# Graph attention on one core: probabilities divided and split before the moves between partitions, moves of 128 KB from two queues

## The edit

The row sums are inverted row chunk by row chunk as soon as an exponential is done, ScalarE multiplies the probabilities by them in place, and VectorE turns the result. High and low parts are made from the turned blocks, before the moves, in one tile (`blocks`) that holds both. The moves then carry both parts, 128 KB each, straight into the tile that TensorE reads; eight are issued by SyncE and eight by ScalarE (all sixteen by SyncE for the graph before the last). TensorE waits for the moves themselves, and VectorE adds the output to the residual without a factor. The nodes of the graph are reordered on the way in (`order`, for the transposed x and the adjacency), so that an output chunk is made of quadrants. ScalarE and VectorE split the four chunks of the next queries first and the next x after them, where they alternated. The diff, cut to its core:

```diff
-        q_t = split_pair("q_t")
+        def both_parts(name):
+            return sb(name, [P, 2 * C * D], F32R)
+        def parts(t):
+            return tuple(t[:, C * D * h:C * D * h + C * D].rearrange("p (c d) -> p c d", c=C) for h in range(2))
+        def in_blocks(t):
+            return t[:].rearrange("p (t h k i j) -> p t h k (i j)", t=S, h=2, i=R, k=R)
+        q_both = both_parts("q_both")
+        q_t = parts(q_both)
         v = [split_pair(f"v{k}") for k in range(2)]
-        p_t = split_pair("p_t")
+        p_both = both_parts("p_both")
+        p_t = in_blocks(p_both)
+        p_t_last = in_blocks(q_both)
...
-        blocks = sb("blocks", [P, S, R, R, Q])
-        p_raw = sb("p_raw", [P, S, R, R, Q])
+        blocks = sb("blocks", [P, S, 2, R, R, Q])
+        to_move = blocks[:].rearrange("p s h k i j -> p s h k (i j)")
+        blocks_r = blocks.bitcast(F32R)
...
-            def move_blocks(b, first=False, quadrants=range(S)):
-                sp.wait_ge(turned, STEPS * b + STEPS)
-                if not first:
-                    sp.wait_ge(pt_lo, STEPS * b)
+            def move_blocks(b, to=p_t, quadrants=range(S)):
+                sp.wait_ge(pt_lo, STEPS * b + STEPS)
                 for s in quadrants:
                     for t in range(S):
-                        sp.dma_start(p_raw[Q * s:Q * s + Q, t], blocks[Q * t:Q * t + Q, s]).then_inc(moved, 16)
+                        sp.dma_start(to[Q * s:Q * s + Q, t].bitcast(F32), to_move[Q * t:Q * t + Q, s]).then_inc(moved, 16)
...
-                move_blocks(b)
+                move_blocks(b, quadrants=sync_quadrants)
...
-            move_blocks(B - 3)
+            move_blocks(B - 3, quadrants=sync_quadrants)
             next_adj(B - 3)
             store_and_load(B - 3, 1)
             next_adj(B - 2)
             move_blocks(B - 2)
             store_and_load(B - 2, 0)
-            move_blocks(B - 1, quadrants=sync_quadrants)
+            move_blocks(B - 1, to=p_t_last, quadrants=sync_quadrants)
...
-            def attend(b, par, half, p_pair, i):
-                (p_hi, p_lo), (v_hi_part, v_lo_part) = p_pair, v[par]
-                pe.wait_ge(pt_lo, STEPS * b + i + 1)
+            def attend(b, par, half, p_parts, i):
+                v_hi_part, v_lo_part = v[par]
                 for j in range(R):
-                    pe.matmul(half[i][:], p_hi[:, i, cols(j)], v_hi_part[:, j, :], start=(j == 0), stop=False)
-                    pe.matmul(half[i][:], p_hi[:, i, cols(j)], v_lo_part[:, j, :], start=False, stop=False)
-                    done = pe.matmul(half[i][:], p_lo[:, i, cols(j)], v_hi_part[:, j, :], start=False, stop=(j == R - 1))
+                    p_hi, p_lo = p_parts[:, i, 0, j, :], p_parts[:, i, 1, j, :]
+                    pe.matmul(half[i][:], p_hi, v_hi_part[:, j, :], start=(j == 0), stop=False)
+                    pe.matmul(half[i][:], p_hi, v_lo_part[:, j, :], start=False, stop=False)
+                    done = pe.matmul(half[i][:], p_lo, v_hi_part[:, j, :], start=False, stop=(j == R - 1))
                 done.then_inc(o_ps, 1)
...
                 pe.wait_ge(q_lo, STEPS * b + 2 * STEPS)
+                pe.wait_ge(moved, MOVES * b + MOVES)
                 for i in range(R):
                     attend(b, par, right, p_t, i)
...
             values(B - 1, 1, left, chunks=late)
+            pe.wait_ge(moved, MOVES * (B - 1))
             for i in range(R):
                 pe.wait_ge(v_lo, STEPS * (B - 1) + i + 1)
                 attend(B - 2, 0, left, p_t, i)
             pe.wait_ge(v_lo, STEPS * (B - 1) + STEPS)
+            pe.wait_ge(moved, MOVES * (B - 1) + END_MOVES)
+            pe.wait_ge(moved_scalar, END_MOVES)
             for i in range(R):
                 pe.wait_ge(exp_done, STEPS * (B - 1) + i + 1)
-                attend(B - 1, 1, right, q_t, i)
+                attend(B - 1, 1, right, p_t_last, i)
         @block.scalar
...
+            def weights(b, par, i):
+                act.wait_ge(inv_ready, STEPS * b + i + 1)
+                act.activation(probs[:, i, :], probs[:, i, :], ACT.Copy, scale=row_inv[:, par, i:i + 1]).then_inc(weighted, 1)
+            def move_blocks(b):
+                act.wait_ge(pt_lo, STEPS * b + STEPS)
+                for s in scalar_quadrants:
+                    for t in range(S):
+                        act.dma_start(p_t[Q * s:Q * s + Q, t].bitcast(F32), to_move[Q * t:Q * t + Q, s]).then_inc(moved, 16)
...
-            def high_pt(b, i, p_pair, last=False):
-                if last:
-                    act.wait_ge(moved, MOVES * b + END_MOVES)
-                    act.wait_ge(moved_scalar, END_MOVES)
-                else:
-                    act.wait_ge(moved, MOVES * b + MOVES)
-                high(p_pair[0][:, i, :].rearrange("p (k s j) -> p s k j", k=R, s=S), p_raw[:, :, i, :, :], pt_hi)
+            def high_pt(b, i):
+                act.wait_ge(turned, STEPS * b + i + 1)
+                high(blocks_r[:, :, 0, :, i, :], blocks[:, :, 1, :, i, :], pt_hi)
...
             def graph(b, par, first=False):
                 exponential(b, par, 0, left)
+                weights(b, par, 0)
                 exponential(b, par, 1, left)
+                weights(b, par, 1)
+                exponential(b, par, 2, left)
+                weights(b, par, 2)
+                high_pt(b, 0)
+                exponential(b, par, 3, left)
+                weights(b, par, 3)
+                for i in range(1, R):
+                    high_pt(b, i)
+                move_blocks(b)
                 if not first:
                     normalise(b - 1, 1 - par)
-                exponential(b, par, 2, left)
-                exponential(b, par, 3, left)
                 act.wait_ge(s_ps, STEPS * b + STEPS)
                 act.wait_ge(xt_loaded, 16 * b + 48)
                 for e in range(C):
-                    high_xt(par, e)
                     high_q(b + 1, e, right)
-                for i in range(R):
-                    high_pt(b, i, p_t)
+                for c in range(C):
+                    high_xt(par, c)
+                for i in range(R):
                     high_v(b + 1, 1 - par, i, left)
...
             for i in range(R):
-                high_pt(B - 2, i, p_t)
-            for i in range(R):
                 exponential(B - 1, 1, i, right)
-            act.wait_ge(turned, STEPS * B)
-            act.wait_ge(pt_lo, STEPS * (B - 1))
-            for k, s in enumerate(scalar_quadrants):
+                weights(B - 1, 1, i)
+                if i >= 2:
+                    high_pt(B - 1, i - 2)
+            high_pt(B - 1, R - 2)
+            high_pt(B - 1, R - 1)
+            for m in late[:-1]:
+                high_v(B - 1, 1, m, left)
+            act.wait_ge(pt_lo, STEPS * B)
+            for s in scalar_quadrants:
                 for t in range(S):
-                    act.dma_start(p_raw[Q * s:Q * s + Q, t], blocks[Q * t:Q * t + Q, s]).then_inc(moved_scalar, 16)
-                high_v(B - 1, 1, late[k], left)
-            for m in late[len(scalar_quadrants):]:
-                high_v(B - 1, 1, m, left)
-            for i in range(R):
-                high_pt(B - 1, i, q_t, last=True)
+                    act.dma_start(p_t_last[Q * s:Q * s + Q, t].bitcast(F32), to_move[Q * t:Q * t + Q, s]).then_inc(moved_scalar, 16)
+                if s == scalar_quadrants[0]:
+                    high_v(B - 1, 1, late[-1], left)
...
+            def inverse_sum(b, par, i):
+                dve.wait_ge(exp_done, STEPS * b + i + 1)
+                dve.reciprocal(row_inv[:, par, i:i + 1], row_sum[:, par, i:i + 1]).then_inc(inv_ready, 1)
             def turn(b, i):
-                dve.wait_ge(exp_done, STEPS * b + i + 1)
-                dve.transpose(blocks[:, :, i, :, :].rearrange("p s k j -> p k s j"),
+                dve.wait_ge(weighted, STEPS * b + i + 1)
+                dve.transpose(blocks[:, :, 1, :, i, :].rearrange("p s k j -> p k s j"),
                               probs[:, i, :].rearrange("p (k s j) -> p k s j", k=R, s=S)).then_inc(turned, 1)
...
-            def low_pt(b, i, p_pair):
+            def low_pt(b, i):
                 dve.wait_ge(pt_hi, STEPS * b + i + 1)
-                split = [t[:, i, :].rearrange("p (k s j) -> p s k j", k=R, s=S) for t in p_pair]
-                low(split[1], p_raw[:, :, i, :, :], split[0], pt_lo)
-            def inverse_sums(b, par):
-                dve.wait_ge(exp_done, STEPS * b + STEPS)
-                dve.reciprocal(row_inv[:, par, :], row_sum[:, par, :]).then_inc(inv_ready, 1)
-                dve.wait_ge(inv_ready, b + 1)
-                dve.wait_ge(resid_ready, STEPS * b + STEPS)
+                low(blocks_r[:, :, 1, :, i, :], blocks[:, :, 1, :, i, :], blocks_r[:, :, 0, :, i, :], pt_lo)
             def output(b, par, i, half):
                 dve.wait_ge(o_ps, STEPS * b + i + 1)
-                dve.scalar_tensor_tensor(y[par][:, i, :], half[i][:], row_inv[:, par, i:i + 1],
```

(54 more changed lines are left out.)

## The computation

```python
Q = x @ Wq; K = x @ Wk; V = x @ Wv
sc = einsum('bld,bmd->blm', Q, K) * scale          # scale = 512 ** -0.5
sc = where(adj == 0, -inf, sc)                     # rows with no edge: all 0
w = softmax(sc, axis=-1)
y = x + einsum('blm,bmd->bld', w, V) @ Wo + bo
return layer_norm(y, gamma, beta)                  # eps = 1e-5
```

## The kernel as it stood

| | before |
|---|---|
| median of 3 runs | 1428.74 us (1428.55 to 1428.78) |
| time of the profiled execution | 1428.36 us |
| its span, first to last instruction | 1426.6 us |
| TensorE (PE) busy | 1419.1 us, 99% |
| VectorE (DVE) busy | 841.3 us, 59% |
| ScalarE (ACT) busy | 486.4 us, 34% |
| GpSimd (POOL) busy | 553.3 us, 39% |
| granted TensorE clock, mean | 0.999 of full speed |

### Its profile

The page is one execution under the profiler, slowest core; times in us unless marked ns, Lnnn a source line. Parts: engine busy times, 40 slices in busy tenths (PEclk is TensorE's granted clock), DMA queues, the critical chain, the costliest instruction groups (busy, mean ns, idle before and its releaser), DMA issues.

```text
span 1426.6 us, 17642 instructions
## 1 busy us (share of the span) xinstructions
PE 1419.1 (99%) x6248; PEld 1174.5 (82%) x6248; DVE 841.3 (59%) x1636; ACT 486.4 (34%) x921; POOL 553.3 (39%) x517
## 2 busy tenths in 40 slices
PE   9999999999999999999999999999999999999998
PEld 7888888888888888888888888888888888888886
DVE  5455655656556556556565565565565665655647
ACT  5332343332433323433324333234333243332332
POOL 1123344423344323444233444234442334442445
PEclk9999999999999999999999999999999999999999
DMA  8114432344432344323444323443234443234332
GB/s 287 52 67 148 148 117 67 123 134 147 133 93 92 125 145 147 118 74 117 133 147 140 92 88 125 143 147 118 81 111 131 147 146 93 83 125 142 119 119 89
DMA packets 82865, 173.02 MB, mean 121 GB/s; under 512 B 10656, under 2 KB 10912, under 8 KB 78752
## 3 DMA queue, kind: packets, MB, share of 16 engines
q1 hardware_dynamic: 82320, 172.01, 38.1%
q10 hardware_dynamic: 528, 0.79, 0.2%
HBM read 105.64 MB, written 33.55 MB: 98 GB/s over the span
## 4 chain that ended last, share of the span: by engine, by line
PE 99%; DVE 0%; issue 0%; DVEq 0%
PE bank L242 24%; PE bank L240 24%; PE bank L241 24%; PE bank L268 8%; PE bank L266 8%; PE bank L267 8%; PE bank L286 1%; PE bank L291 1%; PE bank L290 1%; PE bank L277 0%; DVEq L32 0%; DVE y L513 0%; DVE stats L518 0%; DVE mean_var L521 0%; DVE x_t_hi L523 0%
## 5 line engine op out<-in xcount | busy, mean ns | idle before, releaser
L629 POOL TENSOR_TENSOR y<-y,bo_bc 128x512 f32<-128x512 f32 x128 | 161.7, 1296 | 667.6 <-DMA y<-in_x 667.6
L351 ACT ACTIVATE probs<-bank,neg_max 128x512 f32<-128x512 f32 x128 | 87.8, 686 | 522.8 <-DVE neg_max L484 522.8
L643 POOL TENSOR_TENSOR y<-y,gamma_bc 128x512 f32<-128x512 f32 x120 | 151.8, 1299 | 124.8 <-ACT y L357 124.8
L240 PE MATMUL bank<-x_t_hi,m_qk_hi 128*128 128x512 f32 x512 | 199.2, 389 | 0.0
L241 PE MATMUL bank<-x_t_lo,m_qk_hi 128*128 128x512 f32 x512 | 199.2, 389 | 0.0
L242 PE MATMUL bank<-x_t_hi,m_qk_lo 128*128 128x512 f32 x512 | 199.2, 389 | 0.0
L240 PE MATMUL bank<-m_vo_hi,x_t_hi 128*128 128x512 f32 x512 | 199.2, 389 | 0.0
L241 PE MATMUL bank<-m_vo_lo,x_t_hi 128*128 128x512 f32 x512 | 199.2, 389 | 0.0
L242 PE MATMUL bank<-m_vo_hi,x_t_lo 128*128 128x512 f32 x512 | 199.2, 389 | 0.0
L240 PE MATMUL bank<-x_t_hi,q_t_hi 128*128 128x512 f32 x512 | 199.2, 389 | 0.0
L241 PE MATMUL bank<-x_t_lo,q_t_hi 128*128 128x512 f32 x512 | 199.2, 389 | 0.0
(11 more groups left out here) (77 smaller groups left out, 2055.0 us busy)
## 6 DMA issues: line engine op xcount, KB each, us to landing
x_t_raw<-in_xT SPq DMA_DIRECT2D x32, 1024.0 KB, 8.2
adj_raw<-in_adj SPq DMA_DIRECT2D x32, 1024.0 KB, 5.6
y<-in_x SPq DMA_DIRECT2D x32, 1024.0 KB, 5.3
p_raw<-blocks SPq DMA_DIRECT2D x504, 64.0 KB, 2.0
out_y<-y SPq DMA_DIRECT2D x30, 1024.0 KB, 10.2
out_y<-y SPq DMA_DIRECT2D x8, 256.0 KB, 2.1
p_raw<-in_wvT SPq DMA_DIRECT2D x4, 256.0 KB, 5.8
y<-in_wo SPq DMA_DIRECT2D x4, 256.0 KB, 6.0
```

Of the source, the lines that this page charges most:

```text
L240: pe.matmul(bank[:], a_hi[:, c, a_cols], b_hi[:, c, :], start=(c == 0), stop=False)
L629: pool.tensor_tensor(y[par][:, i, :], y[par][:, i, :], bo_bc[:], ALU.add).then_inc(resid_ready, 1)
L643: pool.tensor_tensor(y[par][:, i, :], y[par][:, i, :], gamma_bc[:], ALU.mult).then_inc(scaled, 1)
```

## A guess before measuring

TensorE, busy 1419.1 of 1426.6 us, was taken to bound the kernel. Loop 0 us, end +1.2 us less some 0.6 us, summed to +0.6 us: 1429.4 us, range 1427.5 to 1434.0.

## Measured

The kernel needs nearly the same time, 0.28% more.

| | before | after |
|---|---|---|
| median of ten runs | 1428.37 us (1427.91 to 1428.79) | 1432.11 us (1430.95 to 1433.70) |
| ratio | | 1.0028 (95%: 1.0020 to 1.0036) |
| profiled execution, span | 1428.36, 1426.6 us | 1433.70, 1431.9 us |
| mean granted TensorE clock | 0.999 | 0.998 |

The change costs 3.7 us by the medians, 0.28% by the ratio. The profiled execution is the slowest of the ten, 1.6 us above their median: its parts show where time is lost, and its 5.3 us of longer span are not the median loss.

What follows compares the result with a forecast made beforehand.

Steps and rivals of the forecast that it cites:

- the likeliest outcome: Whole kernel: a time within 0.2% of the kernel before, chance 0.77, against faster 0.03 and slower 0.20.
- TensorE sets the time, and only new waits or a different end can move it: Whole kernel: TensorE is busy 1419.1 of 1426.6 us, its products unchanged, so the loop has nothing to give back.
- No wait in the loop, so 0 us: Loop: moves land by 683.5 to 686, query splits end about 687, both needed by 691.0; spare 5 us, cost 0.
- The end costs +0.6 us: End: first output chunk +1.2 us later, less some 0.6 us for a lighter addition and absent reciprocals.
- Each division and split of a chunk was priced at 0.69 us: Ahead of a graph's moves: nearly seven passes of a chunk in series, 0.688 us each, 4.6 us.
- the delay of the first output chunk: End, VectorE: last values split behind four ScalarE issues puts the first chunk near 1403.75 instead of 1402.58, +1.2 us.
- The way the forecast named to the slower side: Loop: moves of twice the bytes, adjacency load behind them, land 1 us after 691.0 in 31 graphs; about 1460 us.
- halve the issue time: A graph's moves: two queues of eight issues at 0.63 us take 5.0 us, where sixteen issues took 10.04 us.

## Review

### Why the time lay inside the range and the likeliest outcome was missed

The main cause of the measured loss is the end of the kernel: TensorE stands idle for about 2 us ahead of its very last output stage, because the moves of the last graph's probabilities land after it needs them. With that wait and the late output chunks right behind it taken away (the last graph's blocks in tiles of their own, half the bytes in its moves since their low parts were left out, ScalarE's last values ahead of its issues) the kernel took 1429.07 us, against 1431.59 us for the changed one and 1428.29 us for the one before on the same chip: 2.5 of 3.3 us. From the product ahead of the last two output stages to its last one TensorE took 21.8 us in the traces of that run and of before, and 26.2 and 25.6 us in the two of the changed kernel.

- **TensorE sets the time, and only new waits or a different end can move it: right.** It runs the same 6248 products and is busy 99% of the span in both profiles. In the profiled execution of the changed kernel, the slowest of its ten, the last product starts 5.4 us later than before: 0.5 us are lost at the start, 0.5 us in the loop, 0.6 us ahead of the last stage but one, 2.1 us in the wait, and 1.7 us to the half clock behind it.
- **No wait in the loop, so 0 us: nearly right, by a spare that was much thinner than reckoned.** The forecast put 4.6 us of division and splits ahead of the moves and gave each of the sixteen moves 0.63 us of issue on its queue; in one graph of the loop the moves started 5.8 us later than before, counted from the first product of the queries, issues took 0.94 to 0.95 us each, and the moves landed 2.5 us before TensorE needed them, where the forecast had 5 us. A move took 3.9 us to land in the median, instead of 2.0 us. What came late were the query splits, which stand behind ScalarE's eight issues: 7.6 us of issues and 2.9 us of normalising, where the forecast had 5 and 2.9. In 2 graphs of the traced execution TensorE started its output stage late, for 0.4 us together; in seven traces of this kernel and its variants such losses (starts of two products more than 0.23 us apart, summed) came to between 0.1 and 1.1 us.
- **The end costs +0.6 us: this is the step that failed.** It was worked out from VectorE's first output chunk alone, put at 1403.75 and found at 1406.49. The landing of the last graph's moves, which the forecast had worked out for the loop, was not worked out for the end. Before, they landed 9.8 us ahead of TensorE's last output stage; after, they landed 13.3 us later, at 1412.58, when TensorE had been waiting since 1410.7. Three delays add up. VectorE may not mask the last scores until the moves of the graph before have landed, since they read the tile it turns blocks into; these sixteen moves leave by one queue and take 11.6 us to issue, so it stood idle for 5.3 us and masking started 4.0 us later than before. Division and both splits then stand in series ahead of the last moves: 5.2 us. And these carry twice the bytes: 10.8 us from the first issue to the last landing instead of 6.7. In the loop the second queue makes up for the bytes (10.9 us, and 11.5 us before with one queue and half the bytes); at the end the kernel before used both queues already.
- **Two other terms were off.** Each division and split of a chunk was priced at 0.69 us. At the end a low split of the turned blocks took 0.69 us while GpSimd was idle and 1.69 us during GpSimd's own additions; that the one causes the other was not tested. And the forecast laid the delay of the first output chunk to a split of the values behind four of ScalarE's issues. Before, two such splits stood behind all eight of them; what moved was the start of these issues, from 1392.6 to 1401.8.
- **Which part is worth what.** With the last graph's blocks in tiles of their own, so that masking need not wait, the kernel took 1429.78 us, 1.5 us over the kernel before instead of 3.3. With half the bytes in the last moves it took 1430.09 us, 1.9 us over. With ScalarE's last values moved ahead of its issues alone, which starts the output chunks 3.1 us sooner, it took 1431.27 us, no gain clear of the spread. These gains do not add up, since the first two take away the same wait. Once the moves are in time, VectorE's eight output chunks of 2.36 us, started late, are the last to end, by 0.2 us in the trace with half the bytes. The series of division and splits was not changed alone.
- **The way the forecast named to the slower side, 1 us of waiting in each of 31 graphs and 1460 us, did not come about.** The slow side came from one wait, at the end, that no sum had in it. So the range held the time, 1432.1 us in 1427.5 to 1434.0, by its width and not by a reason that it gave, and the outcome given a chance of 0.77, within 0.2%, was not the measured one.
- **What stays open.** The last 0.8 us. In the trace with the costs of the end taken away, TensorE's last product starts 1.7 us later than before, and all of it is lost at the start (0.8 us) and in the loop (0.9 us); but that was the slowest execution of the eleven. The loop's late query splits are of that size in the traces, and the products of the first 10 us take between 0.4 us less and 0.8 us more than in the trace of before, without order; the run without the costs of the end can't be told from the kernel before (ratio 1.0004, 0.9995 to 1.0014). Open as well is what the half clock after the wait adds to the median. It cost 1.7 us in each of the two traces that showed it, out of three with the wait, but keeping TensorE busy through the wait left the median where it was, and the losses at the start and in the loop, between -0.2 and 1.7 us together in seven traces, are as large.

### What to carry to other kernels

When work is put in series ahead of a transfer, work out the landing anew for each place where the stage order differs, above all for the last items: the loop still had 2.5 us to spare for its moves, while at the end a spare of 9.8 us met a delay of 13.3 us. A tile that is both filled by an engine and read by a transfer turns "landed late" into "next one starts late"; a second tile for the last item alone was worth a little over half of the loss. And an engine that issues transfers itself pays their issue time in its own queue; here that was 0.95 us a move with the DMA engines nearly full, not the 0.63 us read where they were 0.39 busy.

### What the runs showed of the hardware

A second queue for the same bytes saved a fifth of the time, not half. Sixteen moves of 128 KB by one queue took 13.4 us from the first issue at 1373.57 to the masking that waited for them at 1387.01, at 203 to 213 GB/s and a DMA share of 0.91 to 0.94:

```profile
1376.00:1378.00 2.00, 1.00 0.94 213
1378.00:1380.00 2.00, 1.00 0.93 209
1380.00:1382.00 2.00, 1.00 0.91 203
```

The same bytes by two queues took 10.8 us, at 246 to 254 GB/s when full. The forecast had let the second queue halve the issue time and put the last landing 7.1 to 9.6 us after the first issue. The Trainium skill (DMA: Bandwidth & Descriptors, Issuing engines are not separate DMA queues) says that transfers of all issuing engines run on the same 16 DMA engines, and that a second issuer saves only issue time; these windows agree in that the time is far from halved, but the rate too was some 20% higher with two. An issue slowed down along with the transfers, from 0.63 us (64 KB, one queue) to 0.72 us (128 KB, one queue) and 0.95 us (128 KB, two queues), and held up the engine that made it.

After a wait of about 2 us of an otherwise busy TensorE the granted clock fell to 0.50 in two traces and stayed at 1.00 in a third.
